# Edge lookups per partition of 18 sorted edges, in place of one product per column of edges

## The diff under test

The broadcasts, the table of low bytes and the transposed one-hots are left out. Since the edges are sorted, 18 consecutive ones are taken to reach at most four neighbouring nodes; a test of that is added to the one that chooses the general path. `spread` sends the first target of each partition across (one product of 128 columns per tile), `mark_first` compares it with the node numbers, and `to_slots` looks up the values of that node and of the three behind it (one product of 48 columns per tile, from a table that holds three copies shifted by one to three nodes). `edge_sum` adds the three parts of each slot and fills the 18 edges with slot 0, then with slots 1 to 3 by three predicated copies under masks that `place` makes.

```diff
+REACH = 4
+SUM_AT = 2 * P
+SLOT_AT = SUM_AT + 2 * REACH * PARTS * H
...
-        dst_low = nc.dram_tensor("dst_low", [PADDED], BF16, kind="Internal").ap()
...
+                pool.dma_start(dst_next[p0:p1, :].bitcast(I32), dst_pad[TE:TE + E].rearrange("(a b) -> a b", a=NT)[p0:p1, :]).then_inc(p_in, 16)
...
             def first(a):
-                load_dst_low(a + 1, 0)
-                load_dst_low(a + 1, 1)
+                sp.wait_ge(parts_ready, 1)
+                for k in range(1, REACH):
+                    sp.dma_start(edst_parts[0:NT, k, :, :, :], edst_parts[k:NT + k, 0, :, :, :]).then_inc(parts_moved, 16)
                 load_weights()
...
-            def to_edges(a):
+            def spread(a):
 
                 if a.begins(1):
-                    pe.wait_ge(parts_ready, 1)
+                    pe.wait_ge(t_rows, NP * 2)
+                    pe.wait_ge(rel_ready, 1)
                 else:
                     pe.wait_ge(ed_ready, a.n)
                 for u in range(2):
-                    pe.wait_ge(onehotT_ready, a.tile(u) + 1)
-                    for t in range(TE):
-                        mm = pe.matmul(bankB[:, 0:PARTS * SEG * TE].rearrange("p (k s t) -> p k s t", k=PARTS, t=TE)[:, :, u * H:(u + 1) * H, t],
-                                       onehot_t[0:NT, u, t:WIN:TE], edst_parts[0:NT, :, a.tile(u) * H:(a.tile(u) + 1) * H],
-                                       start=True, stop=True)
-                        if t == TE - 1:
-                            mm.then_inc(edge_done, 1)
-                        yield
+                    mm = pe.matmul(bankB[0:NT, u * P:(u + 1) * P], first_low[:, u:u + 1].broadcast_to([P, NT]), ident_low[:, :],
+                                   start=True, stop=True)
+                mm.then_inc(spread_done, 1)
+
+            def to_slots(a):
+
+                if a.begins(1):
+                    pe.wait_ge(parts_moved, 16 * (REACH - 1))
+                pe.wait_ge(mask_ready, a.n + 1)
+                for u in range(2):
+                    at = SUM_AT + u * REACH * PARTS * H
+                    mm = pe.matmul(bankB[:, at:at + REACH * PARTS * H], first_mask[0:NT, u, :],
+                                   edst_parts[0:NT, :, a.tile(u), :, :].rearrange("n k r h -> n k (r h)"), start=True, stop=True)
+                mm.then_inc(edge_done, 1)
...
             def first(a):
                 turn_bounds(None, a)
-                for pair in (a, a + 1):
-                    for _ in to_edges(pair):
-                        pass
+                spread(a)
+                to_slots(a)
 
             def body(f, g, a):
-                small = to_edges(a) if f is not None and a is not None else iter(())
                 plan = plan_of(g)
...
                     if a is not None and s == plan.bounds:
                         turn_bounds(f, a)
-                        for _ in small:
-                            pass
+                        spread(a)
+                    if a is not None and s == plan.rows + 1:
+                        to_slots(a)
...
+                    own.did(dve.scalar_tensor_tensor(dst_next[0:NT, :], dst_next[0:NT, :].bitcast(I32), float(REACH - 1), dst_all[0:NT, :],
+                                                     ALU.subtract, ALU.is_gt))
                 if n == 11:
+                    own.settle()
+                    own.did(dve.tensor_tensor(scr[0:NT, :], scr[0:NT, :], dst_next[0:NT, :], ALU.max))
...
+                own.did(dve.tensor_tensor(offset[:], dst_win[:, a.win, :, :], dst_win[:, a.win, :, 0:1].broadcast_to([P, 2, TE]), ALU.subtract))
+                own.settle()
+                own.did(dve.tensor_copy(first_low[:], here[:, :, 0]))
+                own.did(dve.tensor_tensor(slot_mask[:].rearrange("p k u t -> p k (u t)"),
+                                          offset[:].rearrange("p u t -> p (u t)").unsqueeze(1).broadcast_to([P, REACH - 1, 2 * TE]),
+                                          iota[:, 1:REACH].unsqueeze(2).broadcast_to([P, REACH - 1, 2 * TE]), ALU.is_equal))
...
+            def mark_first(a):
+
+                dve.wait_ge(spread_done, a.n + 1)
+                dve.tensor_scalar(first_mask[0:NT].rearrange("n u e -> n (u e)"), bankB[0:NT, 0:2 * P], node[0:NT, 0:1], None,
+                                  ALU.is_equal).then_inc(mask_ready, 1)
+
             def edge_sum(a):
-                dve.wait_ge(edge_done, a.n * 2 + 2)
-                dve.tensor_reduce(ed[:].rearrange("p s t -> p (s t)"),
-                                  bankB[:, 0:PARTS * SEG * TE].rearrange("p (k c) -> p c k", k=PARTS), AX.X, ALU.add).then_inc(ed_ready, 1)
+
+                dve.wait_ge(edge_done, a.n + 1)
+                slots = bankB[:, SLOT_AT:SLOT_AT + 2 * REACH * H]
+                own.did(dve.tensor_reduce(slots.rearrange("p (a h) -> p a h", h=H),
+                                          bankB[:, SUM_AT:SLOT_AT].rearrange("p (a r h) -> p a h r", r=PARTS, h=H), AX.X, ALU.add))
+                own.settle()
+                slots = slots.rearrange("p (u k h) -> p u k h", u=2, k=REACH)
+                each = ed[:].rearrange("p (u h) t -> p u h t", u=2)
+                own.did(dve.tensor_copy(each, slots[:, :, 0, :].unsqueeze(3).broadcast_to([P, 2, H, TE])))
+                for k in range(1, REACH):
+                    own.settle()
+                    ins = dve.copy_predicated(each, slot_mask[:, k - 1, :, :].unsqueeze(2).broadcast_to([P, 2, H, TE]),
+                                              slots[:, :, k, :].unsqueeze(3).broadcast_to([P, 2, H, TE]))
+                    if k < REACH - 1:
+                        own.did(ins)
+                ins.then_inc(ed_ready, 1)
...
-            def make_onehot_t(g, u):
-                if g.begins(1):
-                    dve.wait_ge(low_first, 32)
-                else:
-                    dve.wait_ge(dst_low_in[u], g.n * 16)
-                dve.tensor_scalar(onehot_t[0:NT, u, :], onehot_t[0:NT, u, :], node_low[0:NT, g.tile(u):g.tile(u) + 1], None,
-                                  ALU.is_equal).then_inc(onehotT_ready, 1)
...
             def first(a):
                 place(a)
                 new_runs(a)
-                make_onehot_t(a, 0)
-                make_onehot_t(a, 1)
                 edge_parts()
+                mark_first(a)
                 row_bounds(a)
-                edge_sum(a)
                 for c in range(CHUNKS):
                     make_onehot(a, c)
-                make_onehot_t(a + 1, 0)
-                make_onehot_t(a + 1, 1)
...
-                    if run and a is not None and s in (0, 2):
-                        make_onehot_t(a, s // 2)
...
                     if a is not None and s == plan.rows:
+                        mark_first(a)
                         row_bounds(a)
```

More of the change, by code:

```diff
@@ L13 @@
 BF16 = mybir.dt.bfloat16
+U8 = mybir.dt.uint8
 P = 128
@@ L32 @@
 RING = 2
-LOW_AT = 12
 NORMS = 4
@@ L214, in gnn_ffn_kernel @@
         neg_fill = sb("neg_fill", [P, TE], I32)
-        ids_low = sb("ids_low", [P, TILES], BF16)
-        node_low = sb("node_low", [P, TILES])
-        pad_low = sb("pad_low", [P, TE], BF16)
+        ident_low = sb("ident_low", [P, P], BF16)
         w1 = sb("w1", [P, EX * KC, D])
@@ L229, in gnn_ffn_kernel @@
         edst = sb("edst", [P, TILES, H])
-        edst_parts = sb("edst_parts", [P, PARTS, TILES * H], BF16)
+        edst_parts = sb("edst_parts", [P, REACH, TILES, PARTS, H], BF16)
         plan_i = sb("plan_i", [1, P + 1], I32)
@@ L236, in gnn_ffn_kernel @@
         msg_lo = sb("msg_lo", [P, TC, ROW], F32R)
-        onehot_t = sb("onehot_t", [P, 2, WIN], BF16)
+        prep = sb("prep", [P, EB + NT + TILES + 1])
+        first_low = sb("first_low", [P, 2], BF16)
+        first_mask = sb("first_mask", [P, 2, P], BF16)
+        offset = sb("offset", [P, 2, TE])
+        slot_mask = sb("slot_mask", [P, REACH - 1, 2, TE], U8)
         src_win = sb("src_win", [P, WINS, 2, TE], U32)
@@ L301, in gnn_ffn_kernel @@
         x_in = [sem("x_in0"), sem("x_in1")]
-        dst_low_in = [sem("dst_low_in0"), sem("dst_low_in1")]
-        win_first, low_first = sem("win_first"), sem("low_first")
-        low_ready, low_stored = sem("low_ready"), sem("low_stored")
+        win_first = sem("win_first")
         rows_in = [sem(f"rows_in{i}") for i in range(SLOTS)]
@@ L309, in gnn_ffn_kernel @@
             sem("runs_ready"), sem("runs_turned"), sem("carry_ready"), sem("carry_back"))
-        onehot_ready, onehotT_ready, edge_done, ed_ready, parts_ready = (
-            sem("onehot_ready"), sem("onehotT_ready"), sem("edge_done"), sem("ed_ready"), sem("parts_ready"))
+        onehot_ready, spread_done, mask_ready, edge_done, ed_ready, parts_ready, parts_moved = (
+            sem("onehot_ready"), sem("spread_done"), sem("mask_ready"), sem("edge_done"), sem("ed_ready"),
+            sem("parts_ready"), sem("parts_moved"))
         logit_ready, ex_ready, msg_ready, hi_ready, lo_ready, agg_done = (
@@ L366, in gnn_ffn_kernel @@
```

(60 more changed lines are left out.)

## What the kernel has to compute

```python
def gnn(feat, dist, W, w_att_src, w_att_dst, src, dst):    # feat = layernorm(x)
    ft = (feat @ W).reshape(n, H, OUT)                      # n = 6250, H = 4, OUT = 64
    e_src = sum(ft * w_att_src, -1); e_dst = sum(ft * w_att_dst, -1)
    e = e_src[src] + e_dst[dst]                             # 106250 edges x 4 heads
    e = where(e >= 0, e, 0.2 * e)
    ex = exp(e - segment_max(e, dst)[dst])
    a = ex / segment_sum(ex, dst)[dst] * dist
    return segment_sum(ft[src] * a, dst)

x = x + gnn(layernorm(x), ...)
# the experts, gated by w = softmax(layernorm(x) @ Wr + br):
h = relu(bn1(xn @ W1[e] + b1[e])); h = relu(bn2(h @ W2[e] + b2[e]))
x = x + sum_e (h @ Wo[e] + bo[e]) * w[e]
```

## The kernel as it stood

| | |
|---|---|
| time, median of 3 runs | 1559.56 us (1558.78 to 1561.06) |
| span of the profiled execution | 1556.4 us |
| TensorE busy (matmul / weight load) | 1485.0 us, 95% / 1298.3 us, 83% |
| VectorE busy | 1231.7 us, 79% |
| ScalarE busy | 742.2 us, 48% |
| GpSimd busy | 1063.0 us, 68% |
| chain that ended last | PE 82%, DVE 9%, DMA 3% |
| DMA | 187.50 MB, mean 120 GB/s |
| onehot_t from dst_low | 50 transfers of 576.0 KB |
| small products, L761 | 900, 59.1 us busy |

### Profiler output for the unedited kernel

The page is one execution under the profiler, slowest core; times in us unless marked ns, Lnnn a source line. Parts: engine busy times, 40 slices in busy tenths (PEclk is TensorE's granted clock), DMA queues, the critical chain, the costliest instruction groups (busy, mean ns, idle before and its releaser), DMA issues.

```text
span 1556.4 us, 24165 instructions
## 1 busy us (share of the span) xinstructions
PE 1485.0 (95%) x8478; PEld 1298.3 (83%) x8478; DVE 1231.7 (79%) x2302; ACT 742.2 (48%) x1293; POOL 1063.0 (68%) x951
## 2 busy tenths in 40 slices
PE   6928999999999999999999999999999999999998
PEld 4727888878888888888888888888888888888887
DVE  7746787887788888878888888888888888888751
ACT  3500444444455555545555555554555555555543
POOL 4176767777778777777777877777777787787000
PEclk9959999999999999999999999999999999999999
DMA  8776344353543444353344444434334444443000
GB/s 239 203 233 192 110 137 124 106 141 94 144 121 111 122 126 127 103 142 108 103 135 118 112 119 118 128 106 137 108 107 134 119 111 119 129 111 91 18 7 8
DMA packets 106070, 187.50 MB, mean 120 GB/s; under 512 B 38357, under 2 KB 70490, under 8 KB 105919
## 3 DMA queue, kind: packets, MB, share of 16 engines
q0 software_dynamic: 44688, 123.13, 28.5%
q1 hardware_dynamic: 60701, 62.29, 13.9%
q10 hardware_dynamic: 560, 0.52, 0.1%
HBM read 172.72 MB, written 14.42 MB: 120 GB/s over the span
## 4 chain that ended last, share of the span: by engine, by line
PE 82%; DVE 9%; DMA 3%; issue 2%; ACT 2%; POOL 1%; SPq 0%; DVEq 0%; ACTq 0%
PE bankH L831 39%; PE bankY L860 21%; PE bankE L783 5%; PE bankE L784 5%; PE bankB L761 3%; PE bankE L776 2%; DVE gath L1431 1%; POOL gath L675 1%; DVE msg_lo L1437 1%; ACT h L1030 1%; DMA table<-gath 1%; PE bankA L808 1%; DVE x L1506 1%; DMA gath<-table,src_win 1%; PE bankA L799 1%
## 5 line engine op out<-in xcount | busy, mean ns | idle before, releaser
L675 POOL DMA_INDIRECT gath<-table,src_win x900 | 1042.5, 1158 | 336.0 <-issue 245.2
L1030 ACT ACTIVATE h<-bankH,bn_shift,bn_scale 128x250 f32<-128x250 f32 x800 | 400.9, 552 | 314.9 <-PE bankH L831 314.7
L831 PE MATMUL bankH<-h,w 128*128 128x250 f32 x1600 | 380.5, 380 | 2.8 <-ACT h L1030 2.1
L860 PE MATMUL bankY<-wo,h 128*125 128x256 f32 x1600 | 378.4, 379 | 1.1 <-DVE x L1506 1.1
L831 PE MATMUL bankH<-xT,w 128*128 128x250 f32 x1600 | 370.9, 374 | 0.3 <-ACT h L1030 0.3
L860 PEld LDWEIGHTS bankY<-wo,h 128*125 128x125 f32 x1600 | 296.1, 187 | 43.2 <-issue 1.4
L831 PEld LDWEIGHTS bankH<-h,w 128*128 128x128 f32 x1600 | 295.6, 191 | 43.4 <-issue 9.6
L831 PEld LDWEIGHTS bankH<-xT,w 128*128 128x128 f32 x1600 | 296.7, 190 | 32.2 <-ACT h L1030 0.4
L1437 DVE TENSOR_TENSOR msg_lo<-gath,msg_hi 128x2340 fp32r<-128x2340 f32 x90 | 234.3, 2603 | 88.0 <-ACT msg_hi L1002 88.0
L1002 ACT ACTIVATE msg_hi<-gath 128x2340 fp32r<-128x2340 f32 x90 | 193.8, 2154 | 217.0 <-PE bankE L784 192.0
L1506 DVE SCALAR_TENSOR_TENSOR x<-bankY,gate,x 125x256 f32<-125x256 f32 x400 | 173.9, 476 | 116.7 <-PE bankY L860 116.1
(11 more groups left out here) (190 smaller groups left out, 1027.6 us busy)
## 6 DMA issues: line engine op xcount, KB each, us to landing
onehot_t<-dst_low SPq DMA_DIRECT2D x48, 576.0 KB, 5.9
gath<-table,src_win POOLq DMA_INDIRECT x900, 2.9
x_res<-in_x SPq DMA_DIRECT2D x25, 250.0 KB
out<-x SPq DMA_DIRECT2D x25, 250.0 KB
table<-gath SPq DMA_DIRECT2D x25, 227.5 KB
w<-in_L_ffn_W SPq DMA_DIRECT2D x8, 512.0 KB
gath<-in_x SPq DMA_DIRECT2D x5, 672.0 KB
wo<-in_L_ffn_Wo SPq DMA_DIRECT2D x4, 512.0 KB
```

The costliest lines, as they stand in the source:

```text
L675: pool.indirect_dma_start(gath[:, g.slot(u), t, :], None, table, bass.IndirectOffsetOnAxis(src_win[:, g.win, u, t:t + 1], 0)).then_inc(row ...
L831: mm = pe.matmul(target[:, hc * 2 * NT:(hc + 1) * 2 * NT], weights[:, e * KC + c, hc * P:(hc + 1) * P], operand(c), start=(c == 0), stop=( ...
L860: mm = pe.matmul(bankY[0:NT, u * D:(u + 1) * D], h2[:, e % 2, c, u, :], wo[:, e * KC + c, :], start=(c == 0), stop=(c == KC - 1))
L1030: ins = act.activation(target[:, e % 2, hc, :, :].rearrange("p u n -> p (u n)"), source[:, hc * 2 * NT:(hc + 1) * 2 * NT], ACT.Relu, bias= ...
```

## Expected

TensorE was taken to bound the kernel: 50.4 us of small products removed, 8 us of new products added, net 42 us, with 2 us lost to waits on VectorE. Forecast 1519 us, range 1509 to 1532.

## Timing with the edit

New time over old: 0.9784, so faster.

The changed kernel takes 1526.23 us, median of 4 runs (1525.76 to 1528.54), against 1559.99 us before: a ratio of 0.9784, 95% interval 0.977 to 0.9798, or 33.8 us faster. The forecast was 1519 us with 1509 to 1532 as its range, so the time lies inside, on the slow side. The profiled executions span 1524.1 us and 1556.4 us, 32.3 us apart.

The account below looks back on a forecast made before the run.

Parts of the forecast that it names:

- The 36 small products: In TensorE's sequence, pairs 2 to 24: taking them out removes 23 x 2.19 = 50.4 us.
- The four new products: On TensorE in each pair, replacing the 36: 10.3 us from four transposes of 0.43 us, taken as 8.
- VectorE's slack: VectorE before the carries: 0.4 us more per pair against some 8 us of slack in 56; 2 us lost over the run.
- The opening: Before the first rows: three shifted copies, issued behind the windows, land before the first rows do; about zero cost.
- The rival: Second mask late on VectorE every pair, TensorE waits 24 x 2 us; about 1565 us; chance of slower 0.03.

## Review

### Why the prediction was right, and where its terms were off

**The 36 small products are the gain: right.** The prediction took them to lie in TensorE's sequence for 2.19 us a pair in 23 pairs, 50.4 us. The timeline shows 2.21. With broadcasts and one-hots alone left out of the kernel before, and the products kept, the time was 1557.56 us against 1559.46, 2 us and hardly clear of the noise. With 36 such products put back into the changed kernel, the time went from 1526.2 to 1580.4 us, and a pair from 53.92 to 56.13. The main cause of the 33.8 us is that TensorE's sequence, the one that sets the time of a pair, is 2.05 us shorter in each of 23 pairs, 47 us in all. Of these, 13 by the medians and 15 by the profiled executions were lost again, in waits on VectorE and in the opening.

**The four new products: too dear by half.** Taken at 8 us from a piece of four fp32 transposes (0.43 us), they hold TensorE for 0.16 us a pair, 24 x 0.16 = 4 us.

**VectorE's slack: the step that failed.** The prediction saw that the longer sum would stand just ahead of the running maxima, but it took 8 us of slack in a pair of 56 to swallow it, with 2 us lost over the run. TensorE waits for it in each of the 18 pairs from 507 us on, and there a pair shortened by 1.66 us instead of 2.05: 17 x 0.39 = 6.6 us between the first and the last of them. VectorE's added work over a whole pair was forecast well, 0.4 us, and is 0.3 (from 46.8 to 47.1 us busy a pair, over the windows from 400 to 1400 us). But busy time over a pair says nothing about the slack at one place. Between the addition that TensorE's product releases and the running maxima that TensorE comes back for, VectorE worked before for 7.36 us (1004.02 to 1011.38) and was done 0.1 us ahead of TensorE's return at 1011.49: that was all its slack there, and it was the same in the 17 pairs from 511 to 1401 us. After the change it works for 7.86 us (1038.51 to 1046.37). The timeline of VectorE in the changed kernel, in that piece:

```profile
1038.51 0.88 DVE L1504 SCALAR_TENSOR_TENSOR x<-bankY,gate,x 125x256 f32<-125x256 f32 x2 [2.54 <-PE bankY L845]
...
1041.77 0.26 DVE L1380 TENSOR_REDUCE bankB<-bankB 128x32 f32<-128x96 f32 x1
1042.06 0.31 DVE L1385 COPY ed<-bankB 128x144 f32<-128x144 f32 x1
1042.41 1.03 DVE L1388 COPY_PREDICATED ed<-slot_mask,bankB 128x144 f32<-128x144 uint8 x3
1043.34 0.17 DVE L1468 TENSOR_TENSOR logit_r<-bankA,br_all 125x16 f32<-125x16 f32 x1
...
1044.20 0.17 DVE L1478 TENSOR_REDUCE rsum<-rexp 125x2 f32<-125x16 f32 x1 [0.28 <-ACT rexp L1004]
...
1045.92 0.45 DVE L1356 TENSOR_TENSOR_SCAN suffix<-reset,logit 128x152 f32<-128x152 f32 x1
```

and in the kernel before:

```profile
1004.02 0.88 DVE L1506 SCALAR_TENSOR_TENSOR x<-bankY,gate,x 125x256 f32<-125x256 f32 x2 [2.57 <-PE bankY L860]
...
1007.28 0.60 DVE L1385 TENSOR_REDUCE ed<-bankB 128x144 f32<-128x432 f32 x1
1007.80 0.16 DVE L1470 TENSOR_TENSOR logit_r<-bankA,br_all 125x16 f32<-125x16 f32 x1
...
1008.29 0.81 DVE L1400 TENSOR_SCALAR onehot_t<-onehot_t,node_low 125x2304 bf16<-125x2304 bf16 x1
1009.02 0.16 DVE L1480 TENSOR_REDUCE rsum<-rexp 125x2 f32<-125x16 f32 x1
...
1010.93 0.45 DVE L1369 TENSOR_TENSOR_SCAN suffix<-reset,logit 128x152 f32<-128x152 f32 x1
```

TensorE's return in the kernel before, then in the changed one:

```profile
1011.49 0.27 PE L743 MATMUL bankC<-ident,prefix 128*8 128x128 f32 x1
...
1046.43 0.28 PE L721 MATMUL bankC<-ident,prefix 128*8 128x128 f32 x1 [0.29 <-DVE suffix L1356]
```

The sum holds VectorE for 1.57 us instead of 0.52 (start to next start). The one-hot that went away gives back only half of its 0.73 us there, since it had stood where VectorE now waits 0.28 us for ScalarE's exponentials. Another 0.19 us came off the two copies ahead of the scans. With the three predicated copies left out the piece is 6.84 us long, these waits fall from 8.0 us in 20 to 4.2 us in 6, of which 2.8 us are two early ones, and the kernel took 1518.87 us against 1526.23. Moving the whole sum past this place gave nothing (1525.74 us), because TensorE then waited for the low parts of the messages instead (6.7 us, 1.3 before the move).

**The opening: missed.** The prediction took the three shifted copies to land before the first rows, at no cost. They were issued behind eighteen loads of window parts and just ahead of the weights, and landed 14 us after the last issue:

```profile
97.80 13.95 DMA edst_parts<-edst_parts
```

They held the first running maximum by 2.4 to 2.9 us. With the copies issued 15 us earlier the kernel took 1522.81 us. Another 3.2 us lie ahead of the first gather, and 3.2 + 2.9 is nearly all of the 6.3 us. The new test that 18 edges reach at most four nodes (two steps of 1.04 us on VectorE, with 372 KB loaded) may have up to 2 of the 3.2, an estimate from its two steps, but the opening's own spread of up to 3 us leaves that open: without the test the kernel took 1524.04 us.

**The rival (a late second mask takes all back): wrong in size, and nearer than it looks.** The second lookup product needs a mask that VectorE makes from the spread targets. TensorE waited for it in four early pairs, 4.1 us in all, and in none from 417 us on. There it asks for the mask a whole expert step after the product that spreads the first targets, but VectorE finishes the mask late in that step, 0.6 us before the product that reads it starts at 1011.68:

```profile
1010.56 0.48 DVE L1373 TENSOR_SCALAR first_mask<-bankB,node 125x256 bf16<-125x256 f32 x1
```

The terms together: 50.8 - 4 - 6.6 - 4.1 - 6.3 = 29.8 us. The kernel before was also granted a clock of only 0.83 from 350 to 360 us of its profiled execution, a mix of the two levels of 2.4 and 1.2 GHz; TensorE had waited 2.9 us just ahead of it and was busy throughout. The changed kernel had 1.00 there; an estimate of 10 x 0.17 = 1.7 us for that makes 31.5, against 32.3 us between the profiled executions. Against the forecast, the four new products were 4 us cheaper, while the waits cost 9 us more and the opening 6. That the time came out 7 us from the forecast and not 11 is luck: one cost taken too high covered part of two taken too low.

### What to carry to other kernels

A run of small products costs TensorE its full place in the sequence even where each is only 12 columns wide; find it by the start of the next product, not by busy time, and multiply by how often it stands in the sequence that is never idle. Work moved to an engine with slack on average has to be placed against the slack at that place: take the time from what releases that engine to where the busy engine comes back, before and after. A transfer that the first stage waits for belongs ahead of the bulk loads on its queue.

### What the runs showed of the hardware

- A product of 12 columns is no cheaper than one of 128. In a row of 36, each with new weights of 128 columns, one took 2.21 / 36 = 61 ns from start to start; two that stream 128 columns took 0.11 us, 55 ns each. The two kinds differ in more than width: the weights of the 36 are read with a stride, and their loads were recorded at 166 ns, those of the other two at 136. Two of 48 columns, alone between large fp32 products, moved the next product by 0.05 us only; their weight loads began at 1011.47 us, 0.21 us ahead of their own start at 1011.68, while the products ahead are recorded until 1011.84. The Trainium skill, "TensorE: Matmul & The Clock Gate", section "Back-to-back issue gap", says that the spacing of such a stream is set by the weight load and the product together. The trace fits that, in that 12 columns were spaced no closer than 128; but the section's figure of about 81 ns for products that stream 128 columns is above the 55 ns of the two here, and above the 61 ns of the 36. By its section "LDWEIGHTS (loading the stationary operand)", a weight load's time goes by its columns; an estimate from its formula is 128 / 1.2 = 107 ns. The recorded loads of the 36 last 166 ns and overlap, and the measured spacing of 61 ns decides.
- Three predicated copies of 144 elements per partition, with a one-byte mask, took 319 ns each, as much as the plain copy before them (308 ns).
- Three copies of 146.5 KB between partitions of the core's memory landed 14 us after the last issue with gathers and weights under way, and were in after at most 6.4 us (82.6 to 89.02 us) when issued ahead of the weights. Which of the two they queued behind was not tried apart.
- TensorE's granted clock can fall in the middle of unbroken work: from 1099.2 to 1102.6 us of one execution it was 0.53, after 1.00 from 1086 us on with TensorE busy throughout, and the pair of tiles took 1.7 us longer (57.8 us against 56.1).
